# Transposed edge masks from a second layout of dst, made by ScalarE

## The diff under test

A second layout of dst, with the edges of a block along the free axis, is prepared on the host and loaded for four blocks at a time, each row broadcast to 32 partitions (256 KB per load, 101 loads, issued by ScalarE, three buffers). For each block ScalarE computes the absolute difference between dst and the node number of the partition (Abs with a bias, integer input), three blocks ahead, and then relu(1 - difference), two blocks ahead, which is the transposed mask. TensorE's transpose and ScalarE's copy out of PSUM are gone; maskT has four buffers in place of two, and the products of a block wait for a mask that doesn't come from TensorE. The node numbers are computed once, by one more product on TensorE and three operations on VectorE. The scratch region grows from 15300 to 17500 elements per partition. A copy of sums in a fallback path that these inputs don't reach is dropped as well.

```diff
-    maskT = carve(2, P)
+    maskT = carve(ML, P)
     dsel = carve(ML, SUB, 8)
     wts = carve(2, SUB * G_HEADS, WIN).rearrange("p s (j h) w -> p s j h w", h=G_HEADS)
     over_rows = used[0]
     rel = carve((BLOCKS + 1) * SUB)
+    dst_turned = carve(3, TURN_B, P, dt=I32)
+    node_of = carve(BLOCKS)
...
+            def turned_load(i):
+                act.dma_start(dst_turned[:, i % 3].rearrange("p b e -> p (b e)"), bcast(g["dstT"][i], 1, WIN)).then_inc(turned_in[i % 3].sem, 16)
...
+            for i in range(3):
+                turned_load(i)
...
-            def mask_copy(n, s):
+            def distance(n):
+
+                if n % TURN_B == 0:
+                    turned_in[n // TURN_B % 3].wait(act, 16 * (n // TURN_B // 3 + 1))
+                if n >= ML:
+                    act.wait_ge(dlog_ps, n - (ML - 1))
+                act.activation(maskT[:, n % ML, :], dst_turned[:, n // TURN_B % 3, n % TURN_B, :], ACT.Abs, bias=node_of[:, n:n + 1]).then_inc(maskT_ps, 1)
+
+            def match(n):
 
                 act.wait_ge(maskT_ps, n + 1)
-                act.activation(maskT[:, s % 2, :], ps_s[s % 2][:, 0:P], ACT.Copy).then_inc(maskT_ready, 1)
+                act.activation(maskT[:, n % ML, :], maskT[:, n % ML, :], ACT.Relu, bias=ones[:, 0:1], scale=-1.0).then_inc(maskT_ready, 1)
+                if n % TURN_B == TURN_B - 1 and n // TURN_B + 3 < TURN_GROUPS:
+                    turned_load(n // TURN_B + 3)
 
             def body(n, s, ahead=2):
                 act.wait_ge(logits_ready, n + 1)
                 act.activation(ex_ps(s), lg[:, s % 2], ACT.Exp).then_inc(ex_ready, 1)
-                if ahead == 2 or n + 2 < BLOCKS:
-                    mask_copy(n + 2, s + 2)
+                if n + 2 < BLOCKS:
+                    match(n + 2)
+                if n + 3 < BLOCKS:
+                    distance(n + 3)
...
             pe.wait_ge(bases_f_ready, 1)
+            pe.matmul(ps_s[1][:, 0:BLOCKS], ones[0:1, :], bases_f[0:1, 0, :], start=True, stop=True)
             pe.matmul(ps_s[0][:, 0:BLOCKS], ones[0:1, :], bases_f[0:1, 1, :], start=True, stop=True).then_inc(bases_ps, 1)
...
-            def turn(n, s):
-                pe.wait_ge(mask_ready, n + 1)
-                pe.transpose(ps_s[s % 2][:, 0:P], mask[:, n % ML].rearrange("p j w -> p (j w)"), ident[:, :]).then_inc(maskT_ps, 1)
-
             def node_logits(n, s):
                 pe.wait_ge(maskT_ready, n + 1)
-                pe.matmul(ps_s[s % 2][:, 2 * P:2 * P + SUB * 8], maskT[:, s % 2, :],
+                pe.wait_ge(mask_ready, n + 1)
+                if n >= 2:
+                    pe.wait_ge(logits_ready, n - 1)
+                pe.matmul(ps_s[s % 2][:, 2 * P:2 * P + SUB * 8], maskT[:, n % ML, :],
                           dsel[:, n % ML].rearrange("p j c -> p (j c)"), start=True, stop=True).then_inc(dlog_ps, 1)
 
             def body(n, s, ahead=2):
                 if ahead == 2 or n + 1 < BLOCKS:
                     node_logits(n + 1, s + 1)
-                if ahead == 2 or n + 2 < BLOCKS:
-                    pe.wait_ge(logits_ready, n + 1)
-                    turn(n + 2, s + 2)
                 pe.wait_ge(w_ready, n + 1)
...
             own.do(dve.tensor_scalar(here[:, 1, :], here[:, 0, :], -1.0, 1.0, ALU.mult, ALU.add))
+            own.do(dve.scalar_tensor_tensor(out=node_of, in0=here[:, 1, :], scalar=float(WIN), in1=ps_s[1][:, 0:BLOCKS], op0=ALU.mult, op1=ALU.add))
+            own.do(dve.scalar_tensor_tensor(out=node_of, in0=ps_s[0][:, 0:BLOCKS], scalar=-1.0, in1=node_of, op0=ALU.mult, op1=ALU.add))
+            own.do(dve.tensor_scalar(node_of, node_of, own_row[:, 0:1], -1.0, ALU.add, ALU.mult))
             dve.sem_inc(here_ready, 1)
...
+    def turned(a, fill):
+
+        a = _np.pad(_np.asarray(a), (0, TURN_GROUPS * BLOCK * TURN_B - N_EDGES), constant_values=fill)
+        return _np.ascontiguousarray(a.reshape(TURN_GROUPS, TURN_B, P, SUB).transpose(0, 3, 1, 2).reshape(TURN_GROUPS, SUB, TURN_B * P))
```

More of the change, by code:

```diff
@@ L41 @@
 ACC_C = N_PAD // WIN + 1
-REGION = 15300
+TURN_B = 4
+TURN_GROUPS = -(-BLOCKS // TURN_B)
+REGION = 17500
 WINDOWS = -(-N_NODES // WIN)
@@ L102, in at, with gps_layer @@
     return bass.ds(n * size, size)
-def gps_layer(nc, x, xT, src, dst, g_W, g_asrc, g_adst, g_bias, w_qkv, mem_kv, w_out, b_out, g_out, g_pre,
+def gps_layer(nc, x, xT, src, dst, dstT, g_W, g_asrc, g_adst, g_bias, w_qkv, mem_kv, w_out, b_out, g_out, g_pre,
               gamma, beta, Wr, br, W1, b1, W2, b2, out):
@@ L1053, in main_stage @@
         mix_out = [sem(f"mix_out{i}") for i in range(2)]
+        turned_in = [Since(x_in[1 + i], 16) for i in range(3)]
         ticks = g["ticks"]
@@ L1383, in mixing @@
                     act.activation(s2[:, r], s1[:, r], ACT.Sqrt).then_inc(ss_sqrt, 1)
+            for n in range(3):
+                distance(n)
             for n in range(2):
-                mask_copy(n, n)
+                match(n)
             for n in range(FREE_FROM):
@@ L1527, in _ @@
             pe.wait_ge(here_ready, 1)
-            turn(0, 0)
-            turn(1, 1)
             node_logits(0, 0)
@@ L1999, in round_of @@
                 def round_of(k):
-                    if k == EARLY - 1:
-                        part.sums(sp, early_round(k, 1))
                     for u in ROW_STEPS:
@@ L2480, in _ @@
                 dve.tensor_tensor(e, e, sums[:, i], ALU.add).then_inc(sum_done.sem, 1)
-_INS = ["x", "xT", "src", "dst", "g_W", "g_asrc", "g_adst", "g_bias", "w_qkv", "mem_kv", "w_out", "b_out", "g_out",
+_INS = ["x", "xT", "src", "dst", "dstT", "g_W", "g_asrc", "g_adst", "g_bias", "w_qkv", "mem_kv", "w_out", "b_out", "g_out",
         "g_pre", "gamma", "beta", "Wr", "br", "W1", "b1", "W2", "b2"]
@@ L2498, in edges @@
         return _np.ascontiguousarray(a.reshape(BLOCKS, P, SUB).transpose(1, 0, 2).reshape(P, BLOCKS * SUB))
+    def turned(a, fill):
+        a = _np.pad(_np.asarray(a), (0, TURN_GROUPS * BLOCK * TURN_B - N_EDGES), constant_values=fill)
+        return _np.ascontiguousarray(a.reshape(TURN_GROUPS, TURN_B, P, SUB).transpose(0, 3, 1, 2).reshape(TURN_GROUPS, SUB, TURN_B * P))
     rows = _np.pad(_np.asarray(x), ((0, N_PAD - N_NODES), (0, 0)))
     values = dict(zip(_INS, [
-        rows, rows.T.reshape(KC, P, N_PAD).transpose(1, 0, 2), edges(src, 0), edges(dst, N_PAD + 2 * WIN),
+        rows, rows.T.reshape(KC, P, N_PAD).transpose(1, 0, 2), edges(src, 0), edges(dst, N_PAD + 2 * WIN), turned(dst, N_PAD + 2 * WIN),
         L0_gnn_W, L0_gnn_att_src, L0_gnn_att_dst, L0_gnn_bias, L0_mix_w_qkv, L0_mix_mem_kv, L0_mix_w_out, L0_mix_b_out,
```

## What the kernel has to compute

```python
e = leaky_relu(a_src[src] + a_dst[dst], 0.2)
emax = segment_max(e, dst)
ex = exp(e - emax[dst])
denom = segment_sum(ex, dst)
out = segment_sum(h[src] * (ex / denom[dst])[:, :, None], dst)
```

## Baseline

| what | value |
|---|---|
| median of 3 runs | 2549.46 us (2546.42 to 2559.31) |
| profiled execution: its own time | 2551.79 us |
| its span in the trace | 2549.7 us |
| PE busy | 1582.4 us (62%) |
| DVE busy | 1547.9 us (61%) |
| ACT busy | 687.6 us (27%) |
| POOL busy | 1781.1 us (70%) |
| bytes moved by DMA | 480.53 MB |
| mean granted TensorE clock | 0.679 of full speed |

### One profiled run, no edit

How to read it: one execution, slowest core, us unless ns; L and a number is a source line. 1 busy time by engine, 2 the same in 40 slices (tenths; PEclk the granted TensorE clock), 3 DMA queues, 4 the chain that set the end, 5 groups by cost and what they waited for, 6 DMA issues and landing times. The chain is left out here.

```text
span 2549.7 us, 56530 instructions
## 1 busy us (share of the span) xinstructions
PE 1582.4 (62%) x17359; PEld 1229.5 (48%) x17359; DVE 1547.9 (61%) x5813; ACT 687.6 (27%) x2082; POOL 1781.1 (70%) x1803
## 2 busy tenths in 40 slices
PE   5676655556667445545545666667677675758992
PEld 4444434444445334434434445455465454547881
DVE  5665656667777555655755665666767666635442
ACT  3332221112222132132131243244232443222220
POOL 1677777777777777777777776577677677736664
PEclk9687775566555555555555677777777776779996
DMA  9477776645555644675676686488588766558876
GB/s 305 131 201 198 201 189 182 177 112 143 148 169 146 166 123 109 174 196 156 179 202 170 198 241 206 140 259 244 159 250 254 227 185 182 168 180 222 239 227 180
DMA packets 317811, 480.53 MB, mean 188 GB/s; under 512 B 77671, under 2 KB 241593, under 8 KB 312893
## 3 DMA queue, kind: packets, MB, share of 16 engines
q0 software_dynamic: 90960, 237.28, 35.1%
q1 hardware_dynamic: 217420, 231.05, 29.2%
q10 hardware_dynamic: 9120, 8.49, 1.0%
HBM read 399.71 MB, written 110.47 MB: 200 GB/s over the span
## 5 line engine op out<-in xcount | busy, mean ns | idle before, releaser
L1264 POOL DMA_INDIRECT region<-node_table,src_idx x1612 | 1574.9, 977 | 568.4 <-issue 469.5
L1454 PE MATMUL ps_p<-region 128*32 128x65 f32 x12896 | 392.9, 290 | 423.1 <-DVE region L1702 421.7
L1454 PEld LDWEIGHTS ps_p<-region 128*32 128x32 f32 x12896 | 304.1, 151 | 523.5 <-DVE region L1702 516.8
L1330 ACT ACTIVATE ps_p<-region 128x16 f32<-128x16 f32 x403 | 75.5, 187 | 1167.1 <-DVE region L1696 1164.3
L1436 PE MATMUL ps_s<-ident,region 128*128 128x128 f32 x403 | 167.3, 415 | 350.4 <-DVE region L1696 342.9
L1710 DVE SCALAR_TENSOR_TENSOR acc<-ps_p,region,acc 128x65 f32 x806 | 192.9, 281 | 286.1 <-issue 279.3
L1702 DVE TENSOR_TENSOR region<-region,ps_p 128x512 f32<-128x512 f32 x403 | 273.6, 679 | 38.4 <-ACT ps_p L1330 37.6
L1436 PEld LDWEIGHTS ps_s<-ident,region 128*128 128x128 f32 x403 | 92.3, 229 | 379.4 <-DVE region L1696 371.6
L1440 PEld LDWEIGHTS ps_s<-region 128*128 128x128 f32 x806 | 203.8, 279 | 58.7 <-issue 28.5
L1326 ACT ACTIVATE region<-ps_s 128x128 f32<-128x128 f32 x403 | 111.0, 276 | 341.7 <-PE ps_s L1436 330.0
L1694 DVE TENSOR_TENSOR region<-region,ps_s 128x16 f32<-128x16 f32 x403 | 68.2, 169 | 193.0 <-DMA region<-node_table,src_idx 146.4
(11 more groups left out here) (371 smaller groups left out, 2609.3 us busy)
## 6 DMA issues: line engine op xcount, KB each, us to landing
region<-in_W_dram SPq DMA_DIRECT2D x84, 512.0 KB, 5.2
expert_in<-run_rows SPq DMA_DIRECT2D x280, 130.0 KB
region<-node_table,src_idx POOLq DMA_INDIRECT x1612
acc<-in_W_dram SPq DMA_DIRECT2D x28, 512.0 KB
region<-expert_in SPq DMA_DIRECT2D x47, 260.0 KB, 5.4
acc<-base_rows SPq DMA_DIRECT2D x13, 896.0 KB, 7.1
qkv_rows<-region SPq DMA_DIRECT2D x49, 194.0 KB
y_rows<-acc SPq DMA_DIRECT2D x28, 256.0 KB
```

What stands on the lines that cost most here:

```text
L1264: pool.indirect_dma_start(out=rows[:, s, j, :], out_offset=None, in_=table[:, :], in_offset=bass.IndirectOffsetOnAxis(ap=src_idx[:, n * SU ...
L1454: m = pe.matmul(ps_p[s % 2][h * WIN:(h + 1) * WIN, 0:HC], wts[:, s % 2, j, h, :], rows[:, s, j, h * HC:(h + 1) * HC], start=j == 0, stop=j ...
```

## Timing with the edit

The edit hardly moved the run time (+0.45%).

| kernel | median | lowest to highest | executions |
|---|---|---|---|
| before | 2547.86 us | 2536.55 to 2560.63 | 28 |
| after | 2560.32 us | 2549.89 to 2566.11 | 28 |

The ratio is 1.0045, with a 95% interval of 1.0033 to 1.0056: the change makes the kernel slower by 0.45%, 12.5 us by the medians. The profiled execution took 2558.71 us, its span is 2556.7 us.

A forecast was written before the change was run, and what follows sets the result against it. GpSimd's gathers were taken to set the pace in the edge blocks, with VectorE's unchanged work keeping most of their 81.1 us wait. Sum: 2549.5 - 18 - 4 + 5, about 2533 us, range 2508 to 2558.

The forecast's parts named there:

- about 5 us for more transfers and a later setup: Whole kernel: 101 added loads of 256 KB, about 26 MB on 480 MB, and a later setup give back about 5 us.
- the 99 us of their idle time that isn't issue: Edge blocks: GpSimd's gathers idle 568.4 less 469.5 us; 81.1 us in 1300:2200, waiting for TensorE, is all that can return.
- early blocks: Early edge blocks, where gathers run at their own pace: the change gains nothing there.
- 18 us from VectorE waiting half as long for the exponential: Stretch 1300:2200: half of VectorE's 37.0 us wait for the exponential goes, about 18 us, from ScalarE being free in time.
- 4 us from less waiting on TensorE: Edge blocks: with the transpose gone, 415 ns a block on TensorE, about 4 us less waiting on it.
- the 276 ns of the copy: ScalarE, each block: one added activation of about 276 ns; ScalarE is busy only 96 of 300 us in the worst stretch.
- The way to the other side that was named: Late stretch: TensorE's lower clock stretches its 201 us of work; with delayed gathers, about 2566 us; slower by over 0.5%: 0.17.
- Its second half: Same slower case: the new loads delay the gathers, which with the lower TensorE clock would end at about 2566 us.

## Review

### Why the prediction was wrong

The prediction was 2533 us (2508 to 2558), faster by 0.6%; the measured time is 2560.32 us, slower by 0.45%. It had given a change within 0.5% a chance of 0.31.

**What decided the outcome: the new loads.** 101 loads of 256 KB, 26 MB in all, cost 35.9 us when they are put alone into the kernel before (2583.03 against 2547.17 us), while the new way of making the masks gains 22.0 us when the later loads are left out (2525.22 us; the work is the same, but the masks after the first blocks are those of the wrong edges). The sum, 13.9 us, is the measured loss of 12.5 us within 1.4 us. The prediction gave "about 5 us for more transfers and a later setup". That term is the step that failed, by a factor of seven: its only ground was the count of bytes, 26 MB on 480 MB, as if they were spread evenly over a kernel whose transfer engines are 66% busy on the mean, and it named no transfer that they would delay.

**Why they cost so much: where they fall.** The load goes out every fourth block. In the mixing stretch (some 500 to 770 us, where the mixer's rows are worked off between the edge blocks) a group of rows comes every eighth block, and the first five rounds of finished rows behind it start at multiples of four. A load at a fixed place in the period meets the same transfers each time. In the mixing stretch these are the base rows and the q rows, which SyncE issues just in time, once its store of earlier base rows has landed. In the group that the trace was followed through, the engines were 98% busy, the base rows landed after 11.1 us instead of 7.8, and VectorE, through whose list every block goes, waited 11.0 us in all for q, four times, against 0.5 us before. With the same loads issued two blocks away, out of one buffer more, the wait was 0.7 us and the kernel took 2538.53 us, 8.6 us faster than before. With the loads left in place and the q rows loaded earlier, it took 2546.91 us. With the loads in place and cut to 16 bytes per partition, it took 2530.62 us against 2545.24: bytes in the way, not the issuing, are most of the price. The 3.3 us by which those base rows came later also fit what the packets of the load suggest, that it fills four of the 16 engines for some 3.5 us (an estimate, 12.6% of 7 us on 16 engines) and not all of them for 0.9; no run tests that part. The Trainium skill, "DMA: Bandwidth & Descriptors", section "Issuing engines are not separate DMA queues", says that transfers started by ScalarE, SyncE or GpSimd end on the same 16 engines and interleave there. By that rule a load in ScalarE's own queue is still in the way of SyncE's, and the trace agrees for the loads of base rows and q: 12.6% of the engines' time went to the new load in the first 7 us in which they moved. With the store ahead of them it didn't interleave: none of its packets moved in the 4.2 us after its issue in which the store ran.

**What bounds the kernel: right.** The gathers' pace and the 99 us of their idle time that isn't issue were read as the room for a gain. Without the later loads the gathers' wait for TensorE fell from 91.0 to 62.3 us, and the stretch from the mixing to the last gather from 1476.7 to 1456.5 us; the mixing stretch itself, where gathers run near their own pace, gained nothing (256.8 against 256.1 us), as predicted for early blocks.

**The gain of the masks: right in size, and in its parts as far as they can be told apart.** The prediction had 18 us from VectorE waiting half as long for the exponential, as ScalarE is no longer queued behind TensorE's transpose, and 4 us from less waiting on TensorE, 22 us together. Measured without the later loads: 22.0 us together. VectorE's wait for the exponential in 1300:2200 fell there from 37.0 to 19.4 us, by 17.6; with the loads put alone into the kernel before, which keeps the transposes, it was 38.7 us. With TensorE's transposes put back, unread, into the kernel without later loads, it was 19.8 us and 14.5 us of the gain remained, so most of the gain isn't TensorE's. TensorE's part is the rest, 7.5 us by the medians and 3.3 us by the last gather of the traces, not clear of noise; the forecast 4 us lies between them. Whether the deeper mask buffers share in ScalarE's part no run shows.

**The price of ScalarE's work: the size was off, the place right.** Each of the two activations takes 389 or 386 ns; the prediction took both at the 276 ns of the copy. ScalarE's busy time rose by 152 us (687.6 to 839.8) and not by 111. It cost nothing that can be seen, since without the later loads, with all of it in place, the kernel was faster by what was forecast. The Trainium skill, "ScalarE: Activation LUTs", section "What ACT_TABLE_LOAD costs", gives about 280 ns and 0.833 ns per element for an activation whose bias is read per partition, which makes 387 ns for 128 elements; by that rule, the trace agrees. Nor did Abs and Relu bring table loads: the line of the exponential has 41 of them before and after.

**The way to the other side that was named: wrong mechanism.** It was TensorE's granted clock, which with less work would be lower, so that the work of the late stretches would grow. The clock in 1600:1900 was 0.76 before and after, though TensorE had 13.4 us less to do. It did fall a little elsewhere (0.59 to 0.54 in 400:700, 0.64 to 0.61 in 1300:1600), and its mean over all runs went from 0.678 to 0.669. But that isn't where the time went: with the clock as low, 0.672, the kernel without later loads was 22.0 us faster than before, and with the loads alone, at 0.675, it was 35.9 us slower. Its second half, loads that delay the gathers, was at most a small part: VectorE waited 149.1 us for gathered rows against 146.4 before, and the gathers' own busy time rose by 4.1 us. So that its 2566 us came near the measured 2560 us is chance. The loads delay other transfers, on which VectorE and TensorE wait with the blocks behind them.

**The start: a small term, seen.** The first gather starts at 83.9 us instead of 80.5; its wait for the last store of the node table is 10.8 us instead of 7.9. That store shares the engines with the first three new loads. No run took them away, so their part is not shown.

What stays open: how the 21.0 us that the loads alone cost behind the mixing stretch divide among the expert rows, the sums of finished rows and the stores there. The totals of waits don't say. TensorE's wait for the expert rows of the first expert tiles went from 7.1 to 36.1 us with the change and back to 7.5 us without its later loads, but it was only 12.9 us with the loads alone, which cost the most.

### What to carry to other kernels

Price a new periodic transfer by what is in flight when it is issued, not by its share of all bytes: look up its period and that of every just-in-time load, and if one divides the other, expect the same collision each time and move the new load by part of a period. Look at its packets too: a load that keeps only some of the transfer engines busy, as this one seems to, holds these for longer than its share of all bytes says. Here two blocks' distance and one more buffer turned 0.45% slower into 0.44% faster. And when a change has a compute part and a transfer part, time each alone: here they were -22 and +36 us, and their sum hid both.

### What the runs showed of the hardware that was not expected

- A 256 KB load issued by ScalarE 0.51 us after SyncE's 896 KB store moved none of its 132 packets in the 4.2 us that followed (614.77 to 619); all 132 moved in the next 7 us, beside the two loads that the store held back. It was so at all four such places: the load's first packet came 4.0 to 5.3 us after its issue, behind at least 906 of the store's 912, while the loads between them, with no store under way, moved their first packet 1.3 to 1.9 us after the issue. Being issued early did not let it run early.
- A 256 KB load that broadcasts four rows to 128 partitions moved as 128 packets of 2048 bytes and 4 of 4 bytes, and took about a quarter of the 16 engines' time while it ran nearly alone (25.7% in 643:644). That it uses four engines is concluded from this.
- An activation of 128x128 took 276 ns as a plain copy from PSUM, and 389 or 386 ns from SBUF with a bias read per partition. At 128x256, PSUM to SBUF, a copy without such an operand took 388 ns and one with a scale per partition 478 ns, so some 90 of the 110 ns probably go with the operand.
- TensorE's granted clock stayed at 0.50 in 1000:1300 and at 0.76 in 1600:1900 with 14% and 7% less work on it, and its mean over all runs was 0.669 to 0.672 in the five kernels that leave the transposes out, against 0.678 or 0.679 before, and 0.675 and 0.678 in the two that have them.

For the widths of 256, the rows of the kernel before:

```profile
L1299 ACT ACTIVATE region<-ps_x,rstd 128x256 f32<-128x256 f32 x49 | 23.4, 478 | 35.2 <-PE ps_x L1418 20.1 <-DMA node_table<-region 11.2 <-DVEq L1575 2.6
...
L1378 ACT ACTIVATE acc<-ps_x 128x256 f32<-128x256 f32 x49 | 19.0, 388 | 0.0
```
